# A graph kernel's edge loop in rounds of 20 tiles, with two tiles of each round copied as columns

### Which function is being tuned?

```python
def _egnn_conv(x, src, dst, edge_attr, W_msg, W_edge, W_root, b):
    msg = x[src] @ W_msg + edge_attr @ W_edge
    agg = jax.ops.segment_max(msg, dst, num_segments=x.shape[0])
    agg = jnp.where(jnp.isneginf(agg), 0.0, agg)
    return agg + x @ W_root + b

def _L1_gnn_ref(x, edge_index, edge_attr, W1, b1, W2, b2, Ws, bs, Wn, bn):
    h = jax.nn.relu(edge_attr @ W1.T + b1)
    w = h @ W2.T + b2
    msg = w * x[src]
    agg = jax.ops.segment_sum(msg, dst, num_segments=x.shape[0])
    return jax.nn.relu(x @ Ws.T + bs + agg @ Wn.T + bn)

h = jnp.maximum(_layernorm(x, axis=-1), 0.0)
x = x + leaky_relu(_egnn_conv(leaky_relu(_egnn_conv(h, ...)), ...))
h = jnp.maximum(_layernorm(x, axis=-1), 0.0)
x = x + _L1_gnn_ref(h, ...)
```

### What was edited?

A round has four batches, 20 tiles, and a layer 162 rounds and 3240 tiles. The last tiles of the second and of the fourth batch are copied as columns and not gathered. ScalarE copies 72 lanes of each of the two, 36 a batch, and VectorE 56, 28 a batch, in every layer. The buffers of the rounds grow by a batch; the one-hots, the aggregates and the features of the node phases share space with other tiles, and the products of the third layer lie in other PSUM banks. The products of the second batch wait for the columns that are copied for it alone by ScalarE, and for all of the round by VectorE. Left out below are the calls of load_idx with the new lists.

```diff
@@ -39,7 +39,7 @@
 SB = 5
-RING = 3
+RING = 4
 T = -(-E // (P * SB * RING)) * SB * RING
 ITERS = T // (SB * RING)
 BATCHES = ITERS * RING
@@ -47,14 +47,13 @@
 ZERO_ROW = P * T
-MAX_REGS = 32
-ACT_COLS = [[(0, 32), (32, 64), (64, 96)], [(0, 32), (32, 60), (60, 88)], [(0, 32), (32, 60), (60, 88)]]
-DVE_COLS = [[(96, 108), (108, 120), (120, 128)], [(88, 104), (104, 116), (116, 128)],
-            [(88, 104), (104, 116), (116, 128)]]
-HEAD, TAIL = 3, 2
+ACT_COLS = [[(0, 0, 32), (0, 32, 36)], [(0, 36, 68), (0, 68, 72)],
+            [(1, 0, 32), (1, 32, 36)], [(1, 36, 68), (1, 68, 72)]]
+DVE_COLS = [[(0, 72, 100)], [(0, 100, 128)], [(1, 72, 100)], [(1, 100, 128)]]
+HEAD, TAIL = 3, 3
 PAIRS = (ITERS - HEAD - TAIL) // 2
-COL_R, COL_C = RING - 1, SB - 1
-POOL_TILES = [SB - (r == COL_R) for r in range(RING)]
+HELPED, COL_C = (1, 3), SB - 1
+POOL_TILES = [SB - (r in HELPED) for r in range(RING)]
 NT = -(-N // P)
@@ -121,17 +120,21 @@
         rows_ring = sb("rows_ring", [P, RING, SB, D])
         state_ring = sb("state_ring", [P, RING, SB, D])
         attr_ring = sb("attr_ring", [DE0, RING, SB * P])
-        lo_hot = sb("lo_hot", [P, RING, SB, P], BF16)
-        hi_hot = sb("hi_hot", [P, RING, SB, HI], BF16)
+        hot_words = RING * SB * P // 2
+        lo_hot = dst_sb[:, 0:hot_words].bitcast(BF16).rearrange("p (r c l) -> p r c l", r=RING, l=P)
+        hi_hot = dst_sb[:, hot_words:hot_words + RING * SB * HI // 2].bitcast(BF16).rearrange(
+            "p (r c h) -> p r c h", r=RING, h=HI)
         hid_ring = sb("hid_ring", [D + 1, RING, SB * P])
-        idx_row = sb("idx_row", [1, P], I32)
-        col_rows = sb("col_rows", [D, 2, P])
+        idx_row = sb("idx_row", [1, len(HELPED), P], I32)
+        col_rows = sb("col_rows", [D, 2, len(HELPED), P])
         row_ring = sb("row_ring", [P, NRING, NB], I32)
-        agg = sb("agg", [P, NRING, NB, D])
+        agg = rows_ring[:, :, :, :].rearrange("p r c d -> p (r c) d")[:, 0:NRING * NB, :].rearrange(
+            "p (q c) d -> p q c d", q=NRING)
         act_t = sb("act_t", [P, NRING, NB, D])
-        feat = sb("feat", [P, NRING, NB, D])
+        feat = state_ring[:, :, :, :].rearrange("p r c d -> p (r c) d")[:, 0:NRING * NB, :].rearrange(
+            "p (q c) d -> p q c d", q=NRING)
         feat_all = sb("feat_all", [D + 2, NPAD])
         store = sb("store", [P, NRING, NB, D])
         stats = sb("stats", [P, NB, 6])
@@ -168,11 +171,11 @@
         bank = [ctx.enter_context(nc.psum_tensor(f"bank{k}", [P, 512], F32)) for k in range(8)]
         term = bank[0:RING]
-        hid_ps = bank[3:5]
+        hid_ps = bank[5:7]
         count_ps = bank[7]
         iota_ps = bank[6][:, P:2 * P]
         tail_ps, shift_ps, whole_ps, before_ps = bank[3], bank[4], bank[5], bank[6]
-        turned_ps = bank[5]
+        turned_ps = bank[7][:, 0:D]
         tr_ps = bank[0:2]
         msg_ps = bank[2:4]
         root_ps = [bank[4:6], bank[6:8]]
@@ -330,19 +333,11 @@
             return feat_cols[0:rows, bass.ds((i * NRING + q) * NB + c, n), :]
-        def load_columns(kind, begin, end):
+        def load_columns(kind, h, begin, end):
             return nc.values_load_multi_w_load_instructions(
-                idx_row[0:1, begin:end], engines=[kind], min_val=0, max_val=N - 1,
+                idx_row[0:1, h, begin:end], engines=[kind], min_val=0, max_val=N - 1,
                 skip_runtime_bounds_check_because="src holds node numbers")[1]
-        def copy_columns(kind, copy, side, begin, end):
-            for first in range(begin, end, MAX_REGS):
-                stop = min(first + MAX_REGS, end)
-                for lane, col in zip(range(first, stop), load_columns(kind, first, stop)):
-                    last = copy(col_rows[:, side, lane:lane + 1], feat_all[0:D, bass.ds(col, 1)])
-            return last
         def node_cols(i, q):
@@ -403,10 +398,11 @@
                 sp.dma_start(attr_ring[0:width, r, :], attr[:, bass.ds(b * (SB * P), SB * P)]
                              ).then_inc(attr_loaded[r], 16)
-            def load_idx(i, begin, end, loaded):
-                lanes = src[begin:end, bass.ds(i * (RING * SB) + (COL_R * SB + COL_C), 1)]
-                with nc.allow_non_contiguous_dma("one index of each lane"):
-                    sp.dma_start(idx_row[0:1, begin:end], lanes.rearrange("p o -> o p")).then_inc(loaded, 16)
+            def load_idx(i, pieces, loaded):
+                for h, begin, end in pieces:
+                    lanes = src[begin:end, bass.ds(i * (RING * SB) + (HELPED[h] * SB + COL_C), 1)]
+                    with nc.allow_non_contiguous_dma("one index of each lane"):
+                        sp.dma_start(idx_row[0:1, h, begin:end], lanes.rearrange("p o -> o p")).then_inc(loaded, 16)
             def first_loads(k):
...
@@ -655,12 +651,13 @@
                     pe.wait_ge(gathered[k][r], (i + 1) * 16 * POOL_TILES[r])
                     cols = POOL_TILES[r] * D
                     last = nc.tensor.matmul(term[r][:, 0:cols], ident[:, :], flat(rows_ring[:, r, 0:POOL_TILES[r], :]),
-                                            start=False, stop=r != COL_R)
-                    if r == COL_R:
-                        pe.wait_ge(act_copied[k], (i + 1) * RING)
+                                            start=False, stop=r not in HELPED)
+                    if r in HELPED:
+                        pe.wait_ge(act_copied[k], i * RING + r + 1)
                         pe.wait_ge(dve_copied[k], (i + 1) * RING)
-                        last = nc.tensor.matmul(term[r][:, COL_C * D:COL_C * D + D], col_rows[:, side, :],
+                        last = nc.tensor.matmul(term[r][:, COL_C * D:COL_C * D + D],
+                                                col_rows[:, side, HELPED.index(r), :],
                                                 MSG_W[k][:, :], start=False, stop=True)
                     last.then_inc(term_ready[k], 1)
@@ -704,11 +701,15 @@
                     if not first:
                         pe.wait_ge(combined[k], (i - 1) * RING + r + 1)
-                    if r == COL_R:
-                        pe.wait_ge(act_copied[k], (i + 1) * RING)
+                    if r in HELPED:
+                        pe.wait_ge(act_copied[k], i * RING + r + 1)
                         pe.wait_ge(dve_copied[k], (i + 1) * RING)
-                        nc.tensor.transpose(turned_ps[:, 0:D], col_rows[:, side, :], ident[0:D, 0:D])
+                        h = HELPED.index(r)
+                        if not (first and h == 0):
+                            pe.wait_ge(cols_kept, i * len(HELPED) + h)
+                        nc.tensor.transpose(turned_ps, col_rows[:, side, h, :], ident[0:D, 0:D])
                     for c in range(SB):
                         last = nc.tensor.matmul(term[r][:, c * D:c * D + D],
                                                 hid_ring[:, r, c * P:c * P + P], wt["w3_e"][:, :],
@@ -854,13 +855,18 @@
                                                  hid_ps[1][0:D, 0:(SB - HALF) * P], ACT.Relu,
                                                  bias=b3_sb[:, 0:1]).then_inc(hid_ready, 1)
-                        act.wait_ge(act_idx_loaded[r], (k * ITERS + i + 1) * 16)
+                        pieces = ACT_COLS[r]
+                        act.wait_ge(act_idx_loaded[r], (k * ITERS + i + 1) * 16 * len(pieces))
                         if not early:
-                            act.wait_ge(term_ready[k], (i - 2) * RING + COL_R + 1)
+                            act.wait_ge(term_ready[k], (i - 2) * RING + HELPED[-1] + 1)
                         act.sem_inc(act_turn, 1)
-                        copy_columns(mybir.EngineType.Activation, nc.scalar.copy, side, *ACT_COLS[k][r]
-                                     ).then_inc(act_copied[k], 1)
+                        for h, begin, end in pieces:
+                            for lane, col in zip(range(begin, end),
+                                                 load_columns(mybir.EngineType.Activation, h, begin, end)):
+                                last = nc.scalar.copy(col_rows[:, side, h, lane:lane + 1],
+                                                      feat_all[0:D, bass.ds(col, 1)])
+                        last.then_inc(act_copied[k], 1)
                 act.wait_ge(feat_t_ready[k], NBATCHES)
                 sided_loop(act, body)
@@ -1037,17 +1043,18 @@
                 def load_lanes(i, r, early):
-                    dve.wait_ge(dve_idx_loaded[r], (k * ITERS + i + 1) * 16)
+                    pieces = DVE_COLS[r]
+                    dve.wait_ge(dve_idx_loaded[r], (k * ITERS + i + 1) * 16 * len(pieces))
                     if not early:
-                        dve.wait_ge(term_ready[k], (i - 2) * RING + COL_R + 1)
+                        dve.wait_ge(term_ready[k], (i - 2) * RING + HELPED[-1] + 1)
                     dve.sem_inc(dve_turn, 1)
-                    begin, end = DVE_COLS[k][r]
```

(24 more changed lines are left out.)

### What does the profiler show before the change?

The page is one execution under the profiler, slowest core; times in us unless marked ns, Lnnn a source line. Parts: engine busy times, 40 slices in busy tenths (PEclk is TensorE's granted clock), DMA queues, the critical chain, the costliest instruction groups (busy, mean ns, idle before and its releaser), DMA issues.

```text
span 11892.5 us, 340627 instructions
## 1 busy us (share of the span) xinstructions
PE 9481.5 (80%) x30390; PEld 6636.1 (56%) x30390; DVE 6735.7 (57%) x36733; ACT 6456.9 (54%) x60010; POOL 8860.1 (75%) x9339
## 2 busy tenths in 40 slices
PE   7888888888888777777777777768888888888887
PEld 6666666666666655555555555545555555555556
DVE  7666666666666355555454545555555555555553
ACT  5555555555555344444444444446666666666664
POOL 5777777777777677777777777767777777777776
DMA  3333333333333333333333333323333333333333
GB/s 100 97 97 97 97 97 97 97 97 97 97 97 97 77 97 97 97 97 97 97 97 97 97 97 97 97 76 91 91 91 90 91 91 91 91 90 91 91 91 78
DMA packets 1088331, 1115.82 MB, mean 94 GB/s; under 512 B 629190, under 2 KB 876968, under 8 KB 1086434
## 3 DMA queue, kind: packets, MB, share of 16 engines
q0 software_dynamic: 298560, 459.19, 19.2%
q1 hardware_dynamic: 788018, 642.99, 17.2%
q10 hardware_dynamic: 112, 0.04, 0.0%
HBM read 606.03 MB, written 495.01 MB: 93 GB/s over the span
## 4 chain that ended last, share of the span: by engine, by line
POOL 44%; issue 29%; DMA 14%; DVE 6%; PE 3%; SPq 3%; DVEq 2%; POOLq 1%; ACT 0%; ACTq 0%
POOL rows_ring L505 42%; DMA rows_ring<-table,src_ring 9%; DMA src_ring<-in_src 4%; DVE col_rows L1050 3%; PE bank L657 2%; POOL agg L540 2%; DVE state_ring L1098 2%; SPq L409 1%; SPq L448 1%; DVEq L1098 1%; DVEq L1092 0%; DVEq L1050 0%; POOLq L274 0%; PE bank L663 0%; DVE rows_ring L1076 0%
## 5 line engine op out<-in xcount | busy, mean ns | idle before, releaser
L505 POOL DMA_INDIRECT rows_ring<-table,src_ring x9030 | 8556.6, 948 | 2888.2 <-issue 2546.1
L344 ACT COPY col_rows<-feat_all 96x1 f32 x58480 | 5703.2, 187 | 4487.1 <-issue 3642.4
L1050 DVE COPY col_rows<-feat_all 96x1 f32 x24080 | 2794.2, 145 | 2472.1 <-PE bank L657 1824.2
L657 PE MATMUL bank<-rows_ring,ident 128*128 128x480 f32 (+1 forms) x2580 | 2401.0, 1034 | 1572.7 <-DMA rows_ring<-table,src_ring 1567.1
L650 PEld LDWEIGHTS bank<-w_edge_sb,attr_ring 32*128 32x128 f32 x12900 | 2843.4, 324 | 739.9 <-issue 635.5
L650 PE MATMUL bank<-w_edge_sb,attr_ring 32*128 32x96 f32 x12900 | 3154.2, 427 | 11.9 <-DMA attr_ring<-in_ea 10.5
L1098 DVE SCALAR_TENSOR_TENSOR state_ring<-state_ring,keep,bank 128x96 f32<-128x96 f32 x6450 | 2027.4, 314 | 619.2 <-issue 51.4
L695 PE MATMUL bank<-attr_ring,w_h_sb 18*96 18x512 f32 x1290 | 1297.4, 1107 | 645.6 <-DMA attr_ring<-in_ea 638.5
L657 PEld LDWEIGHTS bank<-rows_ring,ident 128*128 128x128 f32 x2580 | 646.5, 311 | 1883.5 <-DMA rows_ring<-table,src_ring 1880.2
L713 PE MATMUL bank<-w_e_sb,hid_ring 97*128 97x96 f32 x6450 | 1556.2, 428 | 0.0
L713 PEld LDWEIGHTS bank<-w_e_sb,hid_ring 97*128 97x128 f32 x6450 | 1445.5, 332 | 119.4 <-issue 117.4
(11 more groups left out here) (108 smaller groups left out, 2163.6 us busy)
## 6 DMA issues: line engine op xcount, KB each, us to landing
running<-state_ring SPq DMA_DIRECT2D x1935, 240.0 KB
rows_ring<-table,src_ring POOLq DMA_INDIRECT x9030
attr_ring<-in_ea SPq DMA_DIRECT2D x1290, 80.0 KB
src_ring<-in_src SPq DMA_DIRECT2D x1935, 2.5 KB
attr_ring<-in_ea SPq DMA_DIRECT2D x645, 45.0 KB
idx_row<-in_src SPq DMA_DIRECT2D x1290, 0.0 KB
idx_row<-in_src SPq DMA_DIRECT2D x1075, 0.1 KB
idx_row<-in_src SPq DMA_DIRECT2D x860, 0.1 KB
```

The source lines that it names most:

```text
L344: last = copy(col_rows[:, side, lane:lane + 1], feat_all[0:D, bass.ds(col, 1)])
L505: pool.indirect_dma_start(rows_ring[:, r, c, :], None, table[k][:, :], bass.IndirectOffsetOnAxis(ap=src_ring[:, r, c:c + 1], axis=0),).the ...
L657: last = nc.tensor.matmul(term[r][:, 0:cols], ident[:, :], flat(rows_ring[:, r, 0:POOL_TILES[r], :]), start=False, stop=r != COL_R)
L1050: last = v.tensor_copy(col_rows[:, side, lane:lane + 1], feat_all[0:D, bass.ds(col, 1)])
```

### What were the times without the change?

| what | value |
|---|---|
| time, median of 3 runs (lowest to highest) | 11893.91 us (11893.78 to 11894.84) |
| profiled execution, its own time | 11894.18 us |
| profiled execution, span | 11892.5 us |
| TensorE busy (multiplying) | 9481.5 us, 80% |
| VectorE busy | 6735.7 us, 57%, 36,733 instructions |
| ScalarE busy | 6456.9 us, 54%, 60,010 instructions |
| GpSimd busy | 8860.1 us, 75%, 9,339 instructions |
| chain of waits, by engine | GpSimd 44%, issue 29%, DMA 14%, VectorE 6%, TensorE 3% |
| data moved | 1115.82 MB, mean 94 GB/s |

### What was predicted before the run?

VectorE was taken to bound the kernel: batches of 7.6, 6.6 and 6.9 us, 21.1 x 648 = 13,670 us, plus 584 outside the edge loops, less some overlap, gave about 14,150 us, range 13,400 to 14,900.

### What happened to the run time?

The edit cost 36.7% of the run time.

| | before | after |
|---|---|---|
| time, median (lowest to highest), us | 11893.85 (11892.99 to 11894.84) | 16261.65 (16260.57 to 16269.38) |
| ratio to before, 95% interval | | 1.367 [1.365, 1.370] |
| profiled execution, span, us | 11892.5 | 16260.6 |
| gathers by GpSimd | 9030 | 8748 |
| column copies by VectorE | 24,080 | 54,432 |

The account below looks back on a forecast made before the run.

Parts of the forecast that it names:

- second limit: ScalarE's 36 lanes a batch: 5.7 us, about 6.3 in the third layer; even with a free VectorE some 12,200 us.
- the price of a batch on VectorE: Edge loops: VectorE's time for one batch, 7.6, 6.6 and 6.9 us in the first, second and third layer.
- the read: VectorE's reading of 28 lane numbers into registers before copying: 1.7 us a batch, from ScalarE's 0.063 us a lane.
- The saving: GpSimd's gathers, 2916 instead of 3010 a layer: 353 us saved over three layers if GpSimd stayed the bound.
- The copies and the scan: VectorE's batch: 24 copies before the scan at 2.8 us, and the scan of five steps at 1.9 us.
- small waits: VectorE's waits in a batch of the second layer: 0.2 us allowed.
- one-hots of the first layer: First layer's batches on VectorE: one-hots add 0.81 and 0.66 us, hiding part of the reading, giving 7.6 us a batch.
- some overlap: Whole kernel: an overlap that could not be sized, taken off to reach about 14,150 us.
- outside the three loops: Work outside the edge loops: 584 us stay, added to the three layers' batches.
- strongest rival: VectorE's and ScalarE's register reads vanish under running work, GpSimd stays the bound: 11,541 us; faster had chance 0.04.

### Why was the prediction right on the cause and wrong on the size?

**The main cause.** The change makes VectorE the bound. Its lanes went from 8 to 16 a batch to 28, and for each lane it reads a register (0.068 us by the difference of two runs) and copies a column (0.121 us), both on the path in each of 1944 batches. With its lanes left out the changed kernel took 12,981 instead of 16,262 us; with four lanes less a batch 14,795. The forecast of slower, by VectorE and with ScalarE as the second limit, was right; the time, 14,150 us with a range up to 14,900, was 2,112 us too low. The step that failed is the price of a batch on VectorE: the read was put too low, and what a long loop costs was left out.

**The saving.** It was reckoned that 94 gathers less a layer, of 1.25 us, would save 353 us if GpSimd stayed the bound. It did not: a gather came every 1.74 us in the second layer, and GpSimd has 1% of the chain.

**The copies and the scan.** Twenty-four copies were put at 2.8 us and the scan at 1.9 us; the median batch of the second layer shows 2.86 and 1.86. These terms were right.

**The read was mis-sized.** 28 lanes were put at 1.7 us, from the 0.063 us a lane that ScalarE's idle time showed. VectorE's read takes 2.18 us (median of 1944), 0.078 a lane. That is 0.48 x 1944 = 930 us too little. The trace of the kernel before had VectorE's own reads, for the most part of 12 lanes, in 0.849 us (0.071 a lane):

```profile
L335 ACTq TENSOR_LOAD <-idx_row x1935: 1702/1955/2658, 93.0 to 11729.6; - x194
L335 DVEq TENSOR_LOAD <-idx_row x1935: 593/849/1514, 116.0 to 11721.0; - x194
```

The estimate took one engine's sequencer for the other's, though the copies had shown the difference too: 0.096 us from start to start on ScalarE (32 in 3.06 us) and 0.116 us on VectorE. The Trainium skill, Advanced Engine Details and Errata, Clock Domains, states that on trn2 VectorE's sequencer runs at 0.96 GHz and ScalarE's at 1.2; the traces agree roughly, with 0.116 / 0.096 = 1.21 for copies and 0.078 / 0.061 = 1.28 for reads (28 lanes in 2.18 us against 32 in 1.955).

**The small waits were mis-sized.** 0.2 us a batch was allowed for them. The chain shows 0.17 from the last step's start to the read and 0.22 from the read's end to the first copy, 0.39 us in all. That is another 0.19 x 1944 = 370 us.

**The length of the loop was left out.** No term stood for the loop's end, since before the change VectorE stood only 0.23 us there. The change made a pass of VectorE's loop 599 to 637 instructions instead of 271 to 289, and the gap became 2.8 us. It comes 78 times in each of three layers, 234 x 2.8 = 655 us. With half as many branches back the kernel took 328 us less. Inside such a pass VectorE also stands about 0.35 us longer than usual once every 128 instructions; with four, four and five such gaps a pass that is, as an estimate, 78 x 13 x 0.35 = 355 us, and no run took them away.

Length alone does not decide where the gap behind the branch comes. With one helped tile a round, ScalarE's pass had 374 instructions in the first and in the second layer, and the gap was 2.47 us in the one and 0.21 in the other; VectorE's was 0.23 us with 349 instructions and 2.9 with 311. In all runs no pass of an edge loop on VectorE or ScalarE below 311 had the long gap, and every one above 374 had it; ScalarE's had it already before the change, 2.5 us with 370 to 402 instructions, off the path. The Trainium skill, Runtime: NRT & Kernel Launch, Instruction fetch mechanics, says that a taken branch to a place outside the two 256-instruction pages held stalls for a fetch. The traces go together with that, if a shorter pass can lie across a third page; no run here moved a loop to test it.

**A term that was too high hid a part.** The one-hots of the first layer were put at 1.0 us a batch beyond the second layer's. They cost 0.3: without the batches that hold a branch, a batch took 7.83, 7.53 and 7.79 us in the three layers, where 7.6, 6.6 and 6.9 were put. That is about 450 us the other way, and luck. The terms added up to 14,254 us, and 104 were taken off for some overlap, without a row for it. The trace shows no such gain: 592 us lie outside the three loops, where 584 were put.

The read, the waits, the branch back and the gaps inside a pass, less the one-hots and with the 104 us, make about 1,960 of the 2,112 us. They are medians and estimates, and the rest is not accounted for.

**The second limit.** ScalarE alone was put at some 12,200 us; the terms given for it, 5.7, 5.7 and 6.3 us a batch, make 12,050. With VectorE's lanes left out the kernel took 12,981. ScalarE has a gap of 2.57 us behind its 234 branches, 600 us, a second read of 0.31 us a batch and, in the third layer, a second ReLU of 0.35, and was reckoned without them. No run separates the three.

**The strongest rival** was that reads vanish under running work. They don't: with the same copies, four reads less a batch gave 525 us, give or take the 30 us between two chips.

**The clock is no cause.** TensorE's granted clock was 0.5 (1.2 GHz) in the last two layers of the changed kernel. It fell where the first edge loop ends, at 5,440 to 5,460 us; in the 240 us before, TensorE was busy for 159. The first window below is of the first layer at 1.0, the second of the second layer at 0.5 (matmul L646, busy us and count, then its weight loads, the clock, DMA share and GB/s). A matmul takes 147.52 / 604 = 0.244 us in the one and 155.87 / 640 = 0.244 in the other:

```profile
2000.00:2500.00 500.00, 147.52 (x604) 133.04 (x605) 1.00 0.27 69
7000.00:7500.00 500.00, 155.87 (x640) 140.91 (x640) 0.50 0.29 72
```

With four lanes less the clock stayed at 1.0 while the time moved only by what the lanes cost. The kernel before shows the same without any change: on one chip its mean granted clock was 1.0 in four executions and 0.663 in three, and all seven took 11,872 to 11,874 us. With one helped tile the execution at 1.0 took 12,426 us and the three at 0.661 12,422 to 12,433.

### What carries over to other kernels?

Before work is moved from the bounding engine to one that looks half idle, price its whole loop on the new engine, with register reads, semaphore waits and the gaps between short copies, none of which shows as busy. Here 0.19 us a lane on VectorE, for 56 lanes (10.6 us) and on ScalarE for 72, were given for one gather of 1.25 us. Take the price from the engine that will do the work. Look at how long the loop's body becomes, and at the gap behind its branch: from 0.23 to 2.8 us a pass here. And let a read of many registers begin at a multiple of four.

### What did the runs show of the hardware that was not expected?

- A read of registers from SBUF is one instruction of 0.59 us for 8 lanes, 0.85 for 12, 1.88 for 24 and 2.18 for 28 on VectorE, and the next copy starts 0.22 us after its end.
- A read whose first lane is not a multiple of four took two and a half to three times as long: 5.1 us instead of 1.70 for 22 lanes on ScalarE, 2.65 instead of 1.07 for 10 on VectorE, in the same kernel.
- The gap behind a branch back goes from 0.23 to 2.8 us on VectorE when the loop's body grows from at most 289 to at least 599 instructions. In between it can be either: 0.21 and 2.47 us for two loops of 374 instructions on ScalarE.
- Loops with the long gap also have a short one, 0.35 us more than usual on VectorE and 0.2 on ScalarE, every 128 instructions; loops without it have none.
- At half the granted clock, the 96-column fp32 matmuls of this kernel took as long as at full clock, 0.244 us each, and gathers kept a pace of 1.248 us in the kernel with one helped tile.
